# Maxima tiles 22 ahead of the weight tiles, and the maxima turned in one of their own banks at mid half unit

## The chip, the cores and the metric

One core of a Trainium2 chip runs the whole program. The metric is the device time of one execution in microseconds. TensorE, VectorE, ScalarE, GpSimd (POOL) and SyncE (SP, which here only issues DMAs) each run their own queue in order and meet at semaphores.

## What is computed

Two layers, each with an FFN half before and after its mixer. The stage that the change touches is the attention of the first layer, on 4 sequences of 1024 tokens, 16 query heads of size 8 in 4 groups that share keys and values:

```python
scores = jnp.einsum('bhqd,bhkd->bhqk', q, k) * scale
attn = jax.nn.softmax(scores, axis=-1)
out = jnp.einsum('bhqk,bhkd->bhqd', attn, v)
out = out.transpose(0, 2, 1, 3).reshape(B, S, D_MODEL)
return out @ w_o
```

The softmax subtracts each query's own maximum, so the maximum over all 1024 keys is needed before any weight.

## The kernel before

`attention_stage` (L673) works through 16 units, a unit being one sequence and one key head with its four query heads (G = 4). A unit has two half units of 512 queries (CH). Two passes are made over the scores of a unit.

Pass 1 finds the maxima. It has 32 maxima tiles a unit, 16 (TILES) a half unit. For one tile TensorE (`fill`, L811) writes two matmuls of 512 keys into one of two PSUM tiles `attend_s` (`s1_ps`, two banks each), and VectorE (`take_maximum`, L919, the reduction of L922) reduces 128 queries x 1024 keys to one column of `attend_maxima`. Semaphore `s1_max` counts reductions: a tile waits until the tile two before it is reduced.

When 16 tiles are there, VectorE negates and splits them (`split_maxima`, L925), TensorE turns them by a transpose (`turn_maxima`, L826, the matmul of L832) into PSUM, ScalarE copies them to `attend_minus_m` (`copy_maxima`, L969), and SyncE writes them with four small DMAs into extra rows of `q2` (`put_maxima`, L738, the DMAs of L744). With those rows the score matmuls of pass 2 give scores less their maximum. Semaphores `m_split`, `m_turned`, `m_copied` and `m_in` stand between.

Pass 2 goes through a half unit in 8 steps (KT, the loop over kt in `half_unit`, L880), one per 128 keys. In a step TensorE makes four score tiles (`scores`, L835, into three banks `attend_st`), ScalarE takes their exponentials (L987) into `attend_weights`, and TensorE multiplies the weights of the step before by the values (`values`, L844, L853) into `attend_pv`. The bank of a score tile is free when the exponential of the tile three before it is done. Between the scores stand two places (`between`, L869), which I call slots: slot 2 kt lies behind the first score of a step, slot 2 kt + 1 behind the third. A slot takes one maxima tile, of the next unit: pass 1 runs a whole unit (32 tiles) ahead. The turn stands behind slot 3 of each half unit, in step 1, and uses the bank of `attend_pv`; VectorE splits at the start of the half unit. The last unit has no maxima tiles to make, and its slots take the widening and projecting of the first six chunks (`widen`, `project`, L657 and L664).

The order is that of the code on each engine; nothing plans it. A half unit is written out once for the first, then four in a loop over pairs of units (L726), then three for the end. SyncE's queue holds, besides the maxima rows, the loads of q and k (L412 to L429), the send of the sums (L643) and, in front of attention, the stores of queries and keys and the load of L639.

Of the kernel before, what the change touches and what calls it, by code (L numbers as in the profile page):

```python
# [19 lines left out]
P = 128  # L20
# [34 lines left out]
def nth(n):  # L55


    return n + 1
# [614 lines left out]
def attention_stage(k, units):  # L673

    nc = k.nc
# [10 lines left out]
    SENT = 16 * G  # L688
    with ExitStack() as ctx:
# [9 lines left out]
        maxima_ps = pv_ps[0:2 * G * HT, 0:P]  # L699
# [18 lines left out]
        def following(i, n, half):  # L718

            return (i, n, 1) if half == 0 else (i, n + 1, 0)  # L720

# [88 lines left out]
        def _(pe):  # L810
# [15 lines left out]
            def turn_maxima(i, n, half):  # L826
# [4 lines left out]
                after(pe, s["o_copied"], h - 1)  # L831
                pe.transpose(maxima_ps, minus[:, :, :].rearrange("p a m -> p (a m)"), k.ident[:, :])\  # L832
# [11 lines left out]
            def values(i, n, half, kt):  # L844
                u = unit(i, n)
                pe.wait_ge(s["exp_done"], nth(u * 64 + half * 32 + kt * 4 + 4))
                if kt == 0 and exists(*following(i, n, half)[:2]):

                    pe.wait_ge(s["m_copied"], nth(u * 2 + half + 2))
                elif kt == 0:  # L850
                    pe.wait_ge(s["o_copied"], nth(u * 2 + half))
# [17 lines left out]
            def between(i, n, half, kt, tile):  # L869

                step = half * KT + kt
                if exists(i, n + 1):
                    pass1(i, n + 1, half, 2 * kt + tile)
                elif tile == 1 and 1 <= step <= 2 * attended.EARLY:
                    if step % 2:
                        widen(step // 2)
                    else:
                        project(step // 2 - 1)

            def half_unit(i, n, half, before):  # L880

                u = unit(i, n)
                if half == 0:
                    pe.wait_ge(q2_in[n % 2], nth((i + n // 2 + 1) * (16 * units.LOADS2)))
                    pe.wait_ge(s["v_ready"], nth(u + 1))
                    if exists(i, n + 1):
                        pe.wait_ge(q1_in[(n + 1) % 2], nth((i + (n + 1) // 2 + 1) * (16 * units.LOADS1)))
                    else:
                        pe.wait_ge(s["s1_max"], nth(U * 32))
                pe.wait_ge(m_in[half], nth((u + 1) * MIN))  # L890
                for kt in range(KT):
                    scores(i, n, half, kt, 0)
                    between(i, n, half, kt, 0)
                    scores(i, n, half, kt, 1)
                    scores(i, n, half, kt, 2)
                    between(i, n, half, kt, 1)
                    if kt == 1 and exists(*following(i, n, half)[:2]):
                        turn_maxima(*following(i, n, half))
# [8 lines left out]
            for half in range(2):  # L907
                for m in range(TILES):
                    if half and m == 4:
                        turn_maxima(0, 0, 0)  # L910
                    if half or m > 1:
                        pe.wait_ge(s["s1_max"], nth(half * TILES + m - 1))
# [972 lines left out]
```

## Time and profile before

| | us |
|---|---|
| median of 3 runs | 1544.24 |
| lowest, highest | 1543.66, 1546.77 |
| profiled execution, its own time | 1546.3 |
| profiled execution, span | 1544.5 |
| TensorE matmul busy in the span | 1330.9 (86%) |
| VectorE busy | 1084.7 (70%) |
| ScalarE busy | 893.5 (58%) |
| maxima fill in front of attention | 115.6 to 151.5 |
| attention stage after it | 151.5 to 841 |

The profile is of one execution; its span is the time from the first to the last recorded instruction. Matmul ends are modelled, so rows of TensorE overlap; the starts are what to go by. A row of the timeline gives start, duration, engine, line, output and inputs, the number of instructions merged into it, and in brackets the idle time before it and what ended that.

### The profile page before, as it was taken

To read this page: it belongs to the slowest core of one execution; us is meant where nothing else is said; L and a number is where in the kernel's file an instruction comes from. 1 tells how busy PE (TensorE), PEld (TensorE's weight loads), DVE (VectorE), ACT (ScalarE), POOL (GpSimd) and SP (SyncE) were. 2 spreads that over 40 slices of the span, in tenths; PEclk is the share of its full clock that TensorE was granted. 3 is DMA by queue.
4 is the path that set the end of the run, shared out by engine and by line. 5 is a ranking of instruction groups with operands and counts; after the bars stand their busy time and mean duration, and the time that the engine had idled before them with its cause. 6 is when DMAs were issued, how large, how long until landed. Compare 5 with 4: busy or idle time off the path is not lost. (4 is left out here: it accounts for less than half of the span.)

```text
span 1544.5 us, 30080 instructions
## 1 busy us (share of the span) xinstructions
PE 1330.9 (86%) x8000; PEld 777.7 (50%) x8001; DVE 1084.7 (70%) x2007; ACT 893.5 (58%) x2013; POOL 338.7 (22%) x343
## 2 busy tenths in 40 slices
PE   4787999999999999999997569879994679799991
PEld 3432333333333333333332445569994455489991
DVE  4869899998999999999972576735553766545551
ACT  5420788888888888888875544434552533245550
POOL 1250000000000000000000106734443117734444
PEclk9895899999999999999999679989997779999996
DMA  6954232322333333322110001122222001122215
GB/s 220 338 151 141 81 91 70 98 88 91 98 98 95 93 100 102 102 79 79 69 52 20 1 1 45 51 62 61 60 59 93 28 11 51 51 64 61 59 50 166
DMA packets 77574, 128.54 MB, mean 83 GB/s; under 512 B 16938, under 2 KB 54448, under 8 KB 75848
## 3 DMA queue, kind: packets, MB, share of 16 engines
q1 hardware_dynamic: 68800, 110.76, 23.9%
q0 software_dynamic: 8704, 16.93, 3.4%
q8 instruction: 34, 0.56, 0.2%
q14 instruction: 36, 0.29, 0.1%
HBM read 65.75 MB, written 62.40 MB: 83 GB/s over the span
## 5 line engine op out<-in xcount | busy, mean ns | idle before, releaser
L922 DVE TENSOR_REDUCE attend_maxima<-attend_s 128x1 f32<-128x1024 f32 x512 | 601.5, 1219 | 64.1 <-PE attend_s L816 61.4
L987 ACT ACTIVATE attend_weights<-attend_st 128x512 f32<-128x512 f32 x1024 | 531.8, 600 | 131.1 <-PE attend_st L841 128.1
L841 PE MATMUL attend_st<-mix_q,mix_k 64*128 64x512 f32 x1024 | 371.1, 448 | 3.3 <-ACT attend_weights L987 2.1
L841 PEld LDWEIGHTS attend_st<-mix_q,mix_k 64*128 64x128 f32 x1024 | 169.2, 185 | 326.9 <-ACT attend_weights L987 295.9
L816 PE MATMUL attend_s<-mix_k,mix_q 64*128 64x512 f32 x1024 | 312.0, 466 | 16.2 <-DVE attend_maxima L922 10.7
L853 PE MATMUL attend_pv<-attend_weights,attend_v 128*32 128x512 f32 x2048 | 274.2, 607 | 1.7
L1585 POOL DMA_INDIRECT results<-moe_y,moe_index x144 | 141.5, 983 | 186.9 <-DVE moe_y L1363 182.9
L1346 DVE TENSOR_TENSOR moe_hidden<-moe_silu,moe_up 128x352 f32<-128x352 f32 x144 | 75.0, 521 | 125.3 <-ACT moe_silu L1551 121.4
L1551 ACT ACTIVATE moe_silu<-moe_gate 128x352 f32<-128x352 f32 x144 | 66.7, 463 | 148.9 <-PE moe_up L1456 148.9
L816 PEld LDWEIGHTS attend_s<-mix_k,mix_q 64*128 64x128 f32 x1024 | 127.1, 191 | 47.7 <-DVE attend_maxima L922 31.9
L797 POOL COPY attend_v<-mix_values 128x256 f32 (+1 forms) x16 | 6.4, 400 | 607.3 <-PE attend_pv L853 606.1
L1479 PE MATMUL moe_down<-w_down,moe_ht 128*128 (+1 forms) x864 | 121.0, 276 | 0.1
L1479 PEld LDWEIGHTS moe_down<-w_down,moe_ht 128*128 128x128 f32 (+1 forms) x864 | 107.7, 191 | 1.3 <-issue 0.5
L1577 POOL DMA_INDIRECT regions<-recur_moe_rows,recur_moe_slot x64 | 61.7, 963 | 83.6 <-DVE recur_moe_slot L1273 65.3
L1577 POOL DMA_INDIRECT regions<-mix_moe_rows,mix_moe_slot x64 | 62.6, 979 | 55.9 <-DVE mix_moe_slot L1273 37.6
L853 PEld LDWEIGHTS attend_pv<-attend_weights,attend_v 128*32 128x32 f32 x2048 | 40.8, 108 | 66.1 <-ACT attend_weights L987 31.1
L1467 PE MATMUL moe_ht<-ident,moe_hidden 128*128 128x128 f32 (+1 forms) x432 | 71.2, 273 | 3.1 <-issue 2.1
L1353 DVE TENSOR_TENSOR moe_xt_lower<-moe_turn,moe_xt_upper 128x128 fp32r<-128x128 f32 x144 | 42.0, 292 | 39.5 <-ACT moe_xt_upper L1563 33.0
L1512 ACT ACTIVATE moe_sh_silu<-moe_gate 128x512 f32<-128x512 f32 (+1 forms) x48 | 28.6, 595 | 59.5 <-PE moe_up L1398 59.4
L1203 DVE TENSOR_TENSOR moe_sh_hidden<-moe_sh_silu,moe_up 128x512 f32<-128x512 f32 (+1 forms) x48 | 32.9, 684 | 38.4 <-ACT moe_sh_silu L1512 38.0
L1452 PE MATMUL moe_gate<-mix_upper_gate,moe_xt_upper 128*128 x144 | 59.8, 415 | 0.0
L1557 ACT ACTIVATE moe_ht<-moe_ht 128x256 f32<-128x256 f32 x144 | 54.6, 379 | 5.3 <-PE moe_ht L1467 5.0
(216 smaller groups left out, 1834.6 us busy)
## 6 DMA issues: line engine op xcount, KB each, us to landing
regions<-filler SPq DMA_DIRECT2D x58, 585.0 KB, 4.8
mix_q<-query_halves SPq DMA_DIRECT2D x64, 256.0 KB
moe_rows<-regions SPq DMA_DIRECT2D x144, 65.0 KB, 1.8
mix_q<-query_halves SPq DMA_DIRECT2D x128, 64.0 KB
query_halves<-mix_q_parts SPq DMA_DIRECT2D x16, 256.0 KB, 3.5
mix_k<-key_halves SPq DMA_DIRECT2D x64, 64.0 KB
recur_both<-results SPq DMA_DIRECT2D x4, 1024.0 KB, 9.6
output_both<-results SPq DMA_DIRECT2D x4, 1024.0 KB, 9.5
```

The costliest lines, as they stand in the source:

```text
L816: last = pe.matmul(into[:, side * CH:(side + 1) * CH], q1[n % 2][rows, half, head(r), t * P:(t + 1) * P], k1[n % 2][rows, :], start=True, ...
L841: pe.matmul(st_ps[m % BANKS][:, :], k2[n % 2][rows, kt * P:(kt + 1) * P], q2[n % 2][rows, half, g, :], start=True, stop=True).then_inc(s[" ...
L853: last = pe.matmul(pv_ps[head(r) * 32:(head(r) + 1) * 32, :], v2[n % 2][:, kt, :], weights[kt % 2][:, r, :], start=(kt == 0), stop=(kt == ...
L922: dve.reduce_max(maxima[:, half, r % 2, r // 2, t:t + 1], s1_ps[m % 2][:, :], AX.X)\
L987: act.activation(weights[kt % 2][:, r, :], st_ps[(kt * 4 + r) % BANKS][:, :], ACT.Exp, scale=SCALE)\
L1346: dve.tensor_tensor(hidden[j % 2][:, :], silu[j % 2][:, :], up_ps[j % 2][:, 0:F], ALU.mult)\
L1452: pe.matmul(out[j % 2][:, 0:F], xt_upper[j][:, :], upper, start=True, stop=False)
L1467: last = pe.transpose(ex_ht_ps[0:width, h, :], hidden[(j - 1) % 2][:, first:first + width], k.ident[:, :])
L1479: last = pe.matmul(down_ps[j % 2][:, 0:D], ht[j % 2][0:width, h, :], w["down"][0:width, ds(e, 1), h, :].rearrange("p a f -> p (a f)"), sta ...
L1551: act.activation(silu[j % 2][:, :], gate_ps[j % 2][:, 0:F], ACT.Silu).then_inc(x["ex_silu_done"], 1)
L1577: pool.indirect_dma_start(slots[:, :], bass.IndirectOffsetOnAxis(m["slot"][c][:, n:n + 1], 0), m["rows"][c][:, n, :], None).then_inc(scatt ...
L1585: pool.indirect_dma_start(results[:, :], bass.IndirectOffsetOnAxis(index[j][:, :], 0), y[j][:, :], None, bounds_check=B * T * CHOICES - 1, ...
```

## The change

The lead of pass 1 over pass 2 is cut from 32 tiles to 22 (LEAD). In front of attention 22 tiles are filled instead of 32. A slot `s` of half unit `h` now takes tile `16 h + s + 22` of the unit, or of the next one when that is past 31 (`ahead`). The last tile that a turn needs then sits in slot 9 (LAST); VectorE splits behind it. The turn stands in slot 11 (TURN), into the half of `attend_s` that the tile of slot 11 would use, and that tile waits for ScalarE's copy. The tile of slot 11 goes to slot 12, and slot 13 (CATCH_UP) takes the tiles of slots 12 and 13. ScalarE copies the turned maxima behind the four exponentials of step 5 instead of behind the first of step 1. The first turn stays in the bank of `attend_pv`. The first values of a half unit wait for the copied sums alone. Widening and projecting all move into the last half unit, over its 16 slots (`project_ahead`).

```diff
+    LEAD = 22
+    LAST = 2 * TILES - LEAD - 1
+    TURN, CATCH_UP = LAST + 2, LAST + 4
...
-        maxima_ps = pv_ps[0:2 * G * HT, 0:P]
+        maxima_ps = s1_ps[TURN % 2][0:2 * G * HT, 0:P]
+        first_maxima_ps = pv_ps[0:2 * G * HT, 0:P]
...
+        def ahead(i, n, half, slot):
+
+            tile = half * TILES + slot + LEAD
+            n += tile // (2 * TILES)
+            if exists(i, n):
+                return i, n, tile // TILES % 2, tile % TILES
...
-            def turn_maxima(i, n, half):
+            def turn_maxima(i, n, half, into):
 
                 h = unit(i, n) * 2 + half
                 pe.wait_ge(s["m_split"], nth(h + 1))
                 after(pe, s["m_copied"], h)
-                after(pe, s["o_copied"], h - 1)
-                pe.transpose(maxima_ps, minus[:, :, :].rearrange("p a m -> p (a m)"), k.ident[:, :])\
+                pe.transpose(into, minus[:, :, :].rearrange("p a m -> p (a m)"), k.ident[:, :])\
                   .then_inc(s["m_turned"], 1)
...
-                if kt == 0 and exists(*following(i, n, half)[:2]):
-
-                    pe.wait_ge(s["m_copied"], nth(u * 2 + half + 2))
-                elif kt == 0:
-                    pe.wait_ge(s["o_copied"], nth(u * 2 + half))
+                if kt == 0:
+                    after(pe, s["o_copied"], u * 2 + half)
...
+            def seek(i, n, half, slot):
+
+                tile = ahead(i, n, half, slot)
+                if tile and slot == TURN - 1 and half == 0:
+                    pe.wait_ge(q1_in[(n + 1) % 2], nth((i + (n + 1) // 2 + 1) * (16 * units.LOADS1)))
+                if tile and slot == TURN:
+                    pe.wait_ge(s["m_copied"], nth(unit(i, n) * 2 + half + 2))
+                if tile:
+                    pass1(*tile)
+
+            def between(i, n, half, slot):
+
+
+                if not exists(*following(i, n, half)[:2]):
+                    project_ahead(slot)
+                elif slot < TURN:
+                    seek(i, n, half, slot)
+                elif slot == TURN:
+                    turn_maxima(*following(i, n, half), maxima_ps)
+                elif slot < CATCH_UP:
+                    seek(i, n, half, slot - 1)
+                else:
+                    if slot == CATCH_UP:
+                        seek(i, n, half, slot - 1)
+                    seek(i, n, half, slot)
+
+            def project_ahead(slot):
+                ops = [(widen, 0)]
+                for c in range(attended.EARLY):
+                    ops += [(widen, c + 1), (project, c)] if c + 1 < attended.EARLY else [(project, c)]
+                for n, (op, c) in enumerate(ops):
+                    if slot == n * 2 * KT // len(ops):
+                        if n == 0:
+                            pe.wait_ge(s["s1_max"], nth(U * 32))
+                        op(c)
...
                 for kt in range(KT):
                     scores(i, n, half, kt, 0)
-                    between(i, n, half, kt, 0)
+                    between(i, n, half, 2 * kt)
                     scores(i, n, half, kt, 1)
                     scores(i, n, half, kt, 2)
-                    between(i, n, half, kt, 1)
-                    if kt == 1 and exists(*following(i, n, half)[:2]):
-                        turn_maxima(*following(i, n, half))
+                    between(i, n, half, 2 * kt + 1)
                     scores(i, n, half, kt, 3)
...
             def half_unit(i, n, half, before):
-                if exists(*following(i, n, half)[:2]):
-                    split_maxima(*following(i, n, half))
-                if exists(i, n + 1):
-                    for m in range(TILES):
-                        take_maximum(i, n + 1, half, m)
...
+                for slot in range(TILES):
+                    tile = ahead(i, n, half, slot)
+                    if tile:
+                        take_maximum(*tile)
+                    if slot == LAST and exists(*following(i, n, half)[:2]):
+                        split_maxima(*following(i, n, half))
...
-                        if kt == 1 and r == 0 and exists(*following(i, n, half)[:2]):
-                            copy_maxima(*following(i, n, half))
+                    if kt == TURN // 2 and exists(*following(i, n, half)[:2]):
+                        copy_maxima(*following(i, n, half), maxima_ps)
```

How it moves instructions on TensorE, first the kernel before, first half unit, from the first maxima tile of step 1 to the first score of step 2. In the rows `attend_s<-mix_k,mix_q` is a matmul of a maxima tile (two to a tile), `attend_st` a score, `attend_pv<-attend_weights` the values, `ident,attend_minus` the turn; in brackets the semaphores waited for.

```order
L816 MATMUL attend_s<-mix_k,mix_q 128x512 [waits attend_s1_max]
L816 MATMUL attend_s<-mix_k,mix_q 128x512
L841 MATMUL attend_st<-mix_q,mix_k 128x512 [waits attend_exp_done] x2
L816 MATMUL attend_s<-mix_k,mix_q 128x512 [waits attend_s1_max]
L816 MATMUL attend_s<-mix_k,mix_q 128x512
L832 MATMUL attend_pv<-ident,attend_minus 32x128 [waits attend_m_copied,attend_m_split]
L841 MATMUL attend_st<-mix_q,mix_k 128x512 [waits attend_exp_done]
L853 MATMUL attend_pv<-attend_weights,attend_v 32x512 [waits attend_m_copied,attend_exp_done]
L853 MATMUL attend_pv<-attend_weights,attend_v 32x512 x3
L841 MATMUL attend_st<-mix_q,mix_k 128x512 [waits attend_exp_done]
```

The changed kernel on TensorE, first half unit, from the turn in step 5 to the second tile of slot 13 in step 6:

```order
L844 MATMUL attend_s<-ident,attend_minus 32x128 [waits attend_m_copied,attend_m_split]
L853 MATMUL attend_st<-mix_q,mix_k 128x512 [waits attend_exp_done]
L862 MATMUL attend_pv<-attend_weights,attend_v 32x512 [waits attend_exp_done]
L862 MATMUL attend_pv<-attend_weights,attend_v 32x512 x3
L853 MATMUL attend_st<-mix_q,mix_k 128x512 [waits attend_exp_done]
L829 MATMUL attend_s<-mix_k,mix_q 128x512 [waits attend_s1_max,attend_m_copied]
L829 MATMUL attend_s<-mix_k,mix_q 128x512
L853 MATMUL attend_st<-mix_q,mix_k 128x512 [waits attend_exp_done] x2
L829 MATMUL attend_s<-mix_k,mix_q 128x512 [waits attend_s1_max]
L829 MATMUL attend_s<-mix_k,mix_q 128x512
L829 MATMUL attend_s<-mix_k,mix_q 128x512 [waits attend_s1_max]
L829 MATMUL attend_s<-mix_k,mix_q 128x512
```

What moved: the turn went from behind a tile in step 1 to the place of a tile in step 5; the tile behind it waits for the copy as well, and two tiles stand back to back ahead of the fourth score of step 6.

## Rows read from the trace of the kernel before

**Rows 1.** Busy us by stretch: PE, PEld, DVE, ACT, POOL, PEclk, DMA share, GB/s
```profile
115.00:152.00 37.00, 25.62 (x66) 9.47 (x66) 35.47 (x34) 1.55 (x2) 1.33 (x3) 0.50 0.48 141
152.00:163.00 11.00, 11.00 (x41) 4.45 (x40) 8.24 (x10) 6.55 (x13) 0.00 (x0) 0.50 0.15 37
163.00:789.00 626.00, 623.70 (x3821) 243.24 (x3821) 565.68 (x533) 509.98 (x1006) 5.61 (x14) 1.00 0.30 91
789.00:832.00 43.00, 41.54 (x228) 16.30 (x220) 21.21 (x41) 29.80 (x57) 0.00 (x0) 1.00 0.02 5
```

**Rows 2.** Timeline of TensorE, one step in the middle of a half unit
```profile
755.01 0.49 PE L841 MATMUL attend_st<-mix_q,mix_k 64*128 64x512 f32 x1
...
755.60 0.59 PE L816 MATMUL attend_s<-mix_k,mix_q 64*128 64x512 f32 x2
756.19 0.50 PE L841 MATMUL attend_st<-mix_q,mix_k 64*128 64x512 f32 x1
756.62 1.06 PE L853 MATMUL attend_pv<-attend_weights,attend_v 128*32 128x512 f32 x8
757.61 0.50 PE L841 MATMUL attend_st<-mix_q,mix_k 64*128 64x512 f32 x1
```

**Rows 3.** Timeline of ScalarE in that step
```profile
755.54 2.07 ACT L987 ACTIVATE attend_weights<-attend_st 128x512 f32<-128x512 f32 x4 [0.53 <-PE attend_st L841]
```

**Rows 4.** Who waited for whom: us in total, times, longest
```profile
PEld attend_st L841 <- ACT attend_weights L987: 295.9, 457, 1.7
```

**Rows 5.** Timeline of VectorE in that step, and the reductions in all (ns min/median/max)
```profile
755.78 2.35 DVE L922 TENSOR_REDUCE attend_maxima<-attend_s 128x1 f32<-128x1024 f32 x2 [0.24 <-PE attend_s L816]
...
L922 DVE TENSOR_REDUCE attend_maxima<-attend_s x512: 1210/1215/1227, 116.5 to 788.8; 128x1 f32<-128x1024 f32 x171
```

**Rows 6.** Timeline of SyncE's DMA issues in front of attention
```profile
142.47 2.77 SPq L744 DMA_DIRECT2D mix_q<-attend_minus_m  x4
```

**Rows 7.** The page's DMA issues: count, KB each, us to landing
```profile
moe_rows<-regions SPq DMA_DIRECT2D x144, 65.0 KB, 1.8
```

**Rows 8.** Timeline of TensorE: a maxima tile of the fill, and the first score
```profile
139.65 0.79 PE L816 MATMUL attend_s<-mix_k,mix_q 64*128 64x512 f32 x2 [0.34 <-DVE attend_maxima L922]
...
151.55 0.62 PE L841 MATMUL attend_st<-mix_q,mix_k 64*128 64x512 f32 x1
```

**Rows 9.** Timeline of TensorE: turns in the second and in the 29th half unit
```profile
180.48 0.28 PE L832 MATMUL attend_pv<-ident,attend_minus 128*32 128x128 f32 x1
...
750.13 0.53 PE L816 MATMUL attend_s<-mix_k,mix_q 64*128 64x512 f32 x2
750.59 0.28 PE L832 MATMUL attend_pv<-ident,attend_minus 128*32 128x128 f32 x1
750.80 0.50 PE L841 MATMUL attend_st<-mix_q,mix_k 64*128 64x512 f32 x1
```

**Rows 10.** Timeline of VectorE at a split, and of ScalarE's copy after it
```profile
747.39 0.17 DVE L931 TENSOR_SCALAR attend_minus<-attend_maxima 128x16 fp32r<-128x16 f32 x1
747.60 0.18 DVE L933 SCALAR_TENSOR_TENSOR attend_minus<-attend_maxima,attend_minus 128x16 fp32r<-128x16 f32 x1
...
751.00 0.27 ACT L977 ACTIVATE attend_minus_m<-attend_pv 32x128 f32<-32x128 f32 x1 [0.34 <-PE attend_pv L832]
```

**Rows 11.** Timeline of TensorE in the last unit: first scores of steps, one widening
```profile
790.24 0.70 PE L841 MATMUL attend_st<-mix_q,mix_k 64*128 64x512 f32 x3 [0.61 <-issue]
...
800.03 0.73 PE L841 MATMUL attend_st<-mix_q,mix_k 64*128 64x512 f32 x3
800.69 1.12 PE L657 MATMUL attend_s<-mix_q_parts,mix_k_parts 16*128 16x512 f32 x2
...
806.33 0.73 PE L841 MATMUL attend_st<-mix_q,mix_k 64*128 64x512 f32 x3
...
834.24 0.73 PE L841 MATMUL attend_st<-mix_q,mix_k 64*128 64x512 f32 x3
...
836.91 0.73 PE L841 MATMUL attend_st<-mix_q,mix_k 64*128 64x512 f32 x3
```

More of the change, by code:

```diff
@@ L867, in project @@
                 attended.project(pe, units.w, c, out_ps[c % 2]).then_inc(s["out_ready"], 1)
-            def between(i, n, half, kt, tile):
-                step = half * KT + kt
-                if exists(i, n + 1):
[L873 to L878, printed above, removed]
+            def seek(i, n, half, slot):
[28 more added lines that the diff above has]
+                        op(c)
             def half_unit(i, n, half, before):
@@ L885, in half_unit @@
                     pe.wait_ge(s["v_ready"], nth(u + 1))
[L886 to L889, printed above, removed]
                 pe.wait_ge(m_in[half], nth((u + 1) * MIN))
@@ L906, in _ @@
             pe.wait_ge(q1_in[0], nth(16 * units.LOADS1))
-            for half in range(2):
-                for m in range(TILES):
[L909 to L912, printed above, removed]
-                    fill(0, half, m, s1_ps[m % 2])
+            for tile in range(LEAD):
+                if tile > 1:
+                    pe.wait_ge(s["s1_max"], nth(tile - 1))
+                fill(0, tile // TILES, tile % TILES, s1_ps[tile % 2])
+                if tile == TILES + 2:
+                    turn_maxima(0, 0, 0, first_maxima_ps)
             run(pe, half_unit)
@@ L936, in half_unit @@
             def half_unit(i, n, half, before):
-                if exists(*following(i, n, half)[:2]):
-                    split_maxima(*following(i, n, half))
-                if exists(i, n + 1):
-                    for m in range(TILES):
-                        take_maximum(i, n + 1, half, m)
-            for half in range(2):
-                for m in range(TILES):
-                    take_maximum(0, 0, half, m)
-                if half == 0:
+                for slot in range(TILES):
[4 more added lines that the diff above has]
+                        split_maxima(*following(i, n, half))
+            for tile in range(LEAD):
+                take_maximum(0, 0, tile // TILES, tile % TILES)
+                if tile == TILES - 1:
                     split_maxima(0, 0, 0)
@@ L967, in copy_sums, with copy_maxima @@
                 act.activation(o_sb[half][:, :], pv_ps[:, :], ACT.Copy).then_inc(s["o_copied"], 1)
-            def copy_maxima(i, n, half):
+            def copy_maxima(i, n, half, source):
                 u = unit(i, n)
@@ L976, in copy_maxima @@
                     after(act, m_in[1], u * MIN)
-                act.activation(minus_m[:, :], maxima_ps, ACT.Copy).then_inc(s["m_copied"], 1)
+                act.activation(minus_m[:, :], source, ACT.Copy).then_inc(s["m_copied"], 1)
             def half_unit(i, n, half, before):
@@ L988, in half_unit @@
                            .then_inc(s["exp_done"], 1)
[L989 to L990 removed]
+                    if kt == TURN // 2 and exists(*following(i, n, half)[:2]):
+                        copy_maxima(*following(i, n, half), maxima_ps)
                     if kt == 0 and before:
                         copy_sums(i, *before)
[L994 removed]
+            copy_maxima(0, 0, 0, first_maxima_ps)
             run(act, half_unit)
```

1 line of the change is left out of this document (removed).

## The prediction

> **What bounds the kernel now.** Read the busy times by stretch first [rows 1]. From 152 to 841 us the attention stage runs; in its long middle (163 to 789) TensorE is marked busy for 99.6% of the time at the full clock (granted 1.00), ScalarE for 81% and VectorE for 90%. That looks like a TensorE bound, but the next view says otherwise. Take one step of a half unit apart (a step is one pass of the kt loop: four score tiles, the fourth behind two pairs of maxima matmuls, then the values of the step before). It is repeated every 2.60 us: first score at 0, second pair of maxima matmuls at 0.59, fourth score at 1.18, values at 1.61, next step at 2.60 [rows 2]. The fourth score goes into the PSUM bank of the first, so it waits for the first exponential. The four exponentials begin at 0.53 and take 2.07 together [rows 3]; the fourth score starts 0.65 after the first of them. The waits by partner confirm it: the score weight loads waited 295.9 us, 457 times, for ScalarE's exponentials [rows 4]. So the step is a ring of latencies, first score, first exponential, fourth score, values, next first score, and the two pairs of maxima matmuls lie in the gap in it. They are free only while they fit into that gap.
>
> VectorE is almost as tight. Its first reduction of a step starts at 0.77 and two take 2.35 [rows 5], so it is done with a step's maxima 0.52 us into the next step. The second pair of that step, at 0.59, reuses the bank of the second reduction: 0.07 us of room.
>
> **The change, part by part.** All offsets below are from the start of a step; steps of a half unit are numbered 0 to 7, slots (places for a maxima tile) 0 to 15, so step 5 has slots 10 and 11, step 6 has 12 and 13.
>
> Front. The fill in front of attention loses ten maxima tiles (32 to 22), each 1.13 us there. By itself that would be 11.3 us. But the first scores also need the rows with the maxima, which SyncE copies with four DMAs. Their issue begins at 142.47 and takes 2.77 us [rows 6], because SyncE stands before that for the stores of queries and keys, which the change does not touch. The fourth issue starts near 144.6. The nearest small transfer with a landing time took 1.8 us from issue to landing [rows 7], which gives 146.4. Before, the first score ran at 151.55 and the maxima tile 21, the last of the new fill, was filled at 139.65 [rows 8]. So TensorE now waits from about 140.4 to 146.4, and the gain is 151.55 - 146.4 = 5.1 us. Bounds: nothing gained if the rows came only at 151.5, at most 11.3 if they were there already; the row on the four issues excludes both ends by a wide margin.
>
> The Trainium skill, "DMA: Bandwidth & Descriptors", section "Anatomy of one DMA — SWDGE (gpsimd) path", puts a fixed cost of about 2.0 us on a DMA until its semaphore counts. By it the start would be 146.6 and the gain 4.9, an estimate that the sum does not use.
>
> Step 1. The turn of the maxima (one transpose) leaves it. It took from 750.59 to the next score at 750.80, 0.21 us. Turn to turn, 27 half units took 750.59 - 180.48 = 570.11, 21.12 each, which is 0.32 over eight steps of 2.60 [rows 9]; some of that is ScalarE's copy of the sums, which stays. I take -0.21, bounds 0 and -0.32.
>
> Step 5. In slot 11 the turn now stands in place of a pair of maxima matmuls. It waits for the split of the maxima on VectorE, which follows the reduction of slot 9. That reduction ends at 0.52; the split can start right behind it, and its end lay 0.39 behind its start (747.39 to 747.78) [rows 10]. So the turn starts at about 1.0, not at 0.59, and the fourth score queued behind it at 1.22 instead of 1.18: +0.04. This wait is covered by the wait for the first exponential, which is there anyway; without that cover it would be 0.4.
>
> Step 6, first half. The maxima tile of slot 11 was pushed to slot 12 and goes into the bank that the turn used, so it waits until ScalarE has copied the turned maxima. The copy stands behind all four exponentials of step 5, done at 2.60, and takes 0.27 [rows 3, 10]: 2.87. Step 6 began at 2.64, so the tile starts 0.24 into step 6 instead of 0.01.
>
> Step 6, second half. Slot 13 holds two maxima tiles, to catch up. The first finds its bank free long ago. The second needs the bank of the tile that was filled at 0.24. Tile to reduction is 0.76 (0.01 to 0.77), a reduction is 1.22 [rows 5], so it is free at 2.22, and TensorE goes on near 2.3. In its queue behind that wait stand the fourth score, the values of step 5 and all of step 7, and ScalarE waits for them. From a second pair to what follows it took 0.46 (750.13 to 750.59) [rows 9]: the fourth score starts at 2.75 instead of 1.18. Step 6 is **1.57 us longer**. VectorE has nothing to do in that time either: it finished slot 10 at about 2.1 of step 5 and starts slot 11 at 1.0 of step 6, a hole of 1.5 us made by the order. Nothing gives this back: step 7 is again a ring of 2.60, its pairs find VectorE (slots 12 and 13 reduced at 3.4 and 4.6) in time, and so does the next half unit.
>
> Sum for a half unit: -0.21 + 0.04 + 1.57 = +1.40. It applies to the 30 half units that have tiles in slots 11 to 15 (all of units 0 to 14): **+42.0 us**. Bounds for one half unit: as low as -0.2 if the second tile's wait were hidden, as high as 1.9 if the copy came half a microsecond later.
>
> The rows of maxima. Their four DMAs are issued from the new copy on, 2.9 us after the start of step 5; issue of 2.8 and 1.8 less the length of one issue (0.7) put the landing at 6.8. The next half unit begins at 2.64 + 4.17 + 2.60 = 9.4. It is met with 2.6 us to spare, so no term. In front of the send of sums and of the loads SyncE's queue only gets emptier, as these are issued earlier in the half unit; loads for q1 may now start a half unit earlier.
>
> Tail. Before, widening and projecting took one place in each of 12 of 16 steps: two steps with one each took 806.33 - 800.03 = 6.30, so 0.48 more each than a step without (836.91 - 834.24 = 2.67) [rows 11]. That is 5.8 us. Now all 12 stand in the last 8 steps: four steps with one (+0.48, 1.9 us) and four with two. A second one adds at most its whole time on TensorE, 1.12 for a widening, so +1.60 each, 6.4 us. The last projection also waits about 0.7 us for VectorE, which does one chunk after the other. Together 9.0, so +3.2. The 0.61 us that TensorE stood idle at 790.24 for the last reduction goes [rows 11]: **+2.6 us**, bounds 0 and 5. The ten maxima tiles that moved into the last unit lie in the gap of the ring: nothing.
>
> Total: -5.1 + 42.0 + 2.6 = +39.5. The profiled execution had a time of 1546.3 with a span of 1544.5; the median of the three runs was 1544.24, 2 us less. The differences hold for either, so I add to the median: **1583.7 us**.
>
> **The rivals.** First, slot 13's wait is hidden, for instance because the second maxima tile is filled while TensorE would wait for the exponential anyway. Then a half unit changes by -0.21 + 0.04 + about 0.1, and the sum is -2 - 5.1 + 2.6, so 1539.7: faster. It speaks against it that the wait ends at 2.3 and the fourth score could go at 1.18; it would take the reduction of slot 11 to start 1.1 us earlier. It wins if the copy were ahead of the exponentials or the fill of slot 11 did not wait.
>
> Second, the clock falls. The rows show 0.50 (1.2 GHz) in the fill and in the first 11 us of attention [rows 1]; At half the clock the part of the ring that TensorE sets, 1.42 us from the fourth score to the next first one [rows 2], doubles. If the new hole of about 1 us in step 6 cost one such step per half unit, that is 30 x 1.4 = 42 us more: 1626. Against it: from 789 to 832 TensorE was busy 41.5 of 43 us, 97% [rows 1], with idle spells of 0.5 to 0.6 us, and the granted clock stayed 1.00; the half unit of the forecast would be as busy, 95%.
>
> The Trainium skill, "TensorE: Matmul & The Clock Gate", section "What's actually happening", says that the throttled state is the default and activity releases it. By that rule gaps work for this rival; the row of the tail shows gaps that did not bring it about.
>
> Third, the rows of maxima land late, because transfers that SyncE issued earlier still run. It decides from 2.6 us on; each us above costs 31 us. With 2 us more than that (62 us) the time is 1646. The DMA share was 0.30 [rows 1], so there is room.
>
> Fourth, it does what it says and both parts cancel within 3 us: this would take a step 6 only 0.3 us longer.
>
> **How the numbers follow.** Forecast 0.80, hidden wait 0.09, clock 0.04, late rows 0.04, cancelled 0.03. A measurement of this kernel tells about 0.2% (3 us) from no change. Faster is 0.09, same 0.03, slower 0.88. Within the forecast the price of step 6 is least certain: with +0.7 a half unit the time is 1563, with +1.9 it is 1599. The range is 1562 to 1600 and holds the forecast; the others, 0.20, lie outside.
>
> **What would show it.** In the changed profile: first score near 146.4; maxima reductions in front only 22; turns 22.5 us apart; in every half unit one step of about 4.2 us with a gap on TensorE that a maxima reduction ends, and a hole of 1.5 us on VectorE just ahead of it. Wrong if the weight loads of maxima tiles do not wait more for VectorE than before, if turns stay 21.1 apart, or if waits at a half unit's first score appear.

## The result and the profile after

| | before | after |
|---|---|---|
| median of 4 runs each, us | 1545.51 | 1570.46 |
| lowest, highest | 1543.66, 1547.50 | 1569.78, 1571.47 |
| profiled execution, its own time | 1546.3 | 1569.78 |
| profiled execution, span | 1544.5 | 1568.0 |

The changed kernel takes 1.0157 times as long, 95% interval 1.0142 to 1.0171. Slower was right and the time lies in the range, but 13 us under the 1583.7 that I gave: the price of step 6 was set too high.

From the first scores of half units in the two traces, the 23.5 us between the spans lie here:

| part | before | after | difference |
|---|---|---|---|
| start to the first score | 151.55 | 145.44 | -6.11 |
| first half unit (0) | 25.20 | 23.68 | -1.52 |
| half units 1 to 28 | 591.28 | 619.60 | +28.32 (1.01 each) |
| half unit 29 | 22.21 | 22.40 | +0.19 |
| last unit, to the last copy of sums | 50.51 | 53.74 | +3.23 |
| from there to the end | 703.70 | 703.09 | -0.61 |

The page's costliest groups after the change, TensorE and VectorE in attention:

```profile
L949 DVE TENSOR_REDUCE attend_maxima<-attend_s 128x1 f32<-128x1024 f32 x512 | 602.3, 1220 | 98.6 <-PE attend_s L829 98.6
...
L853 PE MATMUL attend_st<-mix_q,mix_k 64*128 64x512 f32 x1024 | 368.8, 444 | 10.0 <-DMA mix_q<-attend_minus_m 5.3
L829 PE MATMUL attend_s<-mix_k,mix_q 64*128 64x512 f32 x1024 | 304.4, 457 | 38.6 <-DVE attend_maxima L949 33.2
L853 PEld LDWEIGHTS attend_st<-mix_q,mix_k 64*128 64x128 f32 x1024 | 169.9, 185 | 319.7 <-ACT attend_weights L1014 285.1
```

The view of waits by partner, after (us in total, times, longest):

```profile
PEld attend_st L853 <- ACT attend_weights L1014: 285.1, 431, 0.9
...
PEld attend_s L829 <- DVE attend_maxima L949: 57.1, 52, 1.6
```

Before, from the page and from the same view:

```profile
L922 DVE TENSOR_REDUCE attend_maxima<-attend_s 128x1 f32<-128x1024 f32 x512 | 601.5, 1219 | 64.1 <-PE attend_s L816 61.4
...
L816 PE MATMUL attend_s<-mix_k,mix_q 64*128 64x512 f32 x1024 | 312.0, 466 | 16.2 <-DVE attend_maxima L922 10.7
```

```profile
PEld attend_s L816 <- DVE attend_maxima L922: 31.9, 56, 1.6
```

The work is the same: 512 reductions, of 1.22 us each. What grew is waiting, and on both sides: VectorE waited 98.6 us for maxima tiles (61.4 before), and TensorE stood before maxima tiles for 33.2 us (10.7 before) until a reduction was done; the weight loads of these tiles waited 57.1 us (31.9 before). The wait for exponentials, the ring of the kernel before, hardly moved, from 295.9 to 285.1 us [rows 4].

Busy times by stretch, after (us, PE, PEld, DVE, ACT, POOL, granted clock, DMA share, GB/s): the wait in front, the middle, the first and the second half of the last unit.

```profile
139.50:145.40 5.90, 0.65 (x2) 0.14 (x2) 2.06 (x2) 0.00 (x0) 0.00 (x0) 0.50 0.14 44
168.00:811.00 643.00, 612.79 (x3750) 239.32 (x3749) 555.95 (x524) 501.16 (x989) 5.61 (x14) 1.00 0.29 87
811.00:832.40 21.40, 19.88 (x121) 7.29 (x117) 19.18 (x15) 17.20 (x35) 0.00 (x0) 1.00 0.24 70
832.40:862.00 29.60, 29.17 (x152) 12.78 (x148) 11.77 (x32) 16.78 (x31) 0.00 (x0) 1.00 0.02 3
```

Against [rows 1] TensorE fell from 99.6% busy in the middle to 95%, and the granted clock stayed at 1.00 (2.4 GHz). Most of this idle 5%, 0.87 of about 1.04 us a half unit, is one gap in step 6. Timeline of TensorE from the turn in step 5 to the start of step 7, after:

```profile
338.17 0.28 PE L844 MATMUL attend_s<-ident,attend_minus 128*32 128x128 f32 x1
338.38 0.49 PE L853 MATMUL attend_st<-mix_q,mix_k 64*128 64x512 f32 x1
338.81 1.07 PE L862 MATMUL attend_pv<-attend_weights,attend_v 128*32 128x512 f32 x8
339.80 0.49 PE L853 MATMUL attend_st<-mix_q,mix_k 64*128 64x512 f32 x1
340.02 0.51 PE L829 MATMUL attend_s<-mix_k,mix_q 64*128 64x512 f32 x2
340.35 0.40 PE L853 MATMUL attend_st<-mix_q,mix_k 64*128 64x512 f32 x2
340.58 0.40 PE L829 MATMUL attend_s<-mix_k,mix_q 64*128 64x512 f32 x2
341.85 0.50 PE L829 MATMUL attend_s<-mix_k,mix_q 64*128 64x512 f32 x2 [0.87 <-DVE attend_maxima L949]
342.19 0.39 PE L853 MATMUL attend_st<-mix_q,mix_k 64*128 64x512 f32 x1
342.51 1.07 PE L862 MATMUL attend_pv<-attend_weights,attend_v 128*32 128x512 f32 x8
343.51 0.49 PE L853 MATMUL attend_st<-mix_q,mix_k 64*128 64x512 f32 x1
```

VectorE in the same stretch, then ScalarE:

```profile
337.73 0.17 DVE L958 TENSOR_SCALAR attend_minus<-attend_maxima 128x16 fp32r<-128x16 f32 x1
...
338.07 1.23 DVE L949 TENSOR_REDUCE attend_maxima<-attend_s 128x1 f32<-128x1024 f32 x1
340.57 3.49 DVE L949 TENSOR_REDUCE attend_maxima<-attend_s 128x1 f32<-128x1024 f32 x3 [1.28 <-PE attend_s L829]
```

```profile
339.62 0.26 ACT L1004 ACTIVATE attend_minus_m<-attend_s 32x128 f32<-32x128 f32 x1
340.33 1.58 ACT L1014 ACTIVATE attend_weights<-attend_st 128x512 f32<-128x512 f32 x3 [0.44 <-PE attend_st L853]
342.62 0.60 ACT L1014 ACTIVATE attend_weights<-attend_st 128x512 f32<-128x512 f32 x1 [0.72 <-PE attend_st L853]
```

Read the three together, with step 6 starting at 339.80. The tile of slot 11 is filled at 0.22, the first of slot 13 at 0.78. VectorE had nothing to do for 1.28 us and starts on slot 11's at 0.77; 1.22 later its bank is free, and the second tile of slot 13 goes in at 2.05 after a gap of 0.87. Only then come the fourth score (2.39), the values (2.71) and step 7 (3.71). ScalarE's last exponential waits 0.72 for that score. Before, the step was 2.60 [rows 2].

The front, TensorE's last fill and first score and SyncE's issue of the rows of maxima, after:

```profile
139.35 0.80 PE L829 MATMUL attend_s<-mix_k,mix_q 64*128 64x512 f32 x2 [0.34 <-DVE attend_maxima L949]
145.44 0.76 PE L853 MATMUL attend_st<-mix_q,mix_k 64*128 64x512 f32 x1 [5.30 <-DMA mix_q<-attend_minus_m]
```

```profile
141.40 2.77 SPq L757 DMA_DIRECT2D mix_q<-attend_minus_m  x4
```

TensorE waits 5.30 us for these rows, as the prediction had it.

### The profile page after: what moved, and what is told of

Its sections match the earlier page's. It is cut to its first block and busy times, and to the rows that moved or that the text cites. A ratio compares the mean times of both kernels' runs of the same rounds, so it can differ in the third digit from the quotient of the medians.

```text
span 1568.0 us, 30067 instructions
## 1 busy us (share of the span) xinstructions
PE 1321.3 (84%) x8000; PEld 775.6 (49%) x8001; DVE 1085.8 (69%) x2007; ACT 893.7 (57%) x2013; POOL 338.7 (22%) x343
## 5 line engine op out<-in xcount | busy, mean ns | idle before, releaser
L949 DVE TENSOR_REDUCE attend_maxima<-attend_s 128x1 f32<-128x1024 f32 x512 | 602.3, 1220 | 98.6 <-PE attend_s L829 98.6
L829 PE MATMUL attend_s<-mix_k,mix_q 64*128 64x512 f32 x1024 | 304.4, 457 | 38.6 <-DVE attend_maxima L949 33.2
L853 PEld LDWEIGHTS attend_st<-mix_q,mix_k 64*128 64x128 f32 x1024 | 169.9, 185 | 319.7 <-ACT attend_weights L1014 285.1
L829 PEld LDWEIGHTS attend_s<-mix_k,mix_q 64*128 64x128 f32 x1024 | 125.4, 189 | 71.4 <-DVE attend_maxima L949 57.1
```

The lines of the kernel that those rows point to most:

```text
L829: last = pe.matmul(into[:, side * CH:(side + 1) * CH], q1[n % 2][rows, half, head(r), t * P:(t + 1) * P], k1[n % 2][rows, :], start=True, ...
L853: pe.matmul(st_ps[m % BANKS][:, :], k2[n % 2][rows, kt * P:(kt + 1) * P], q2[n % 2][rows, half, g, :], start=True, stop=True).then_inc(s[" ...
L949: dve.reduce_max(maxima[:, half, r % 2, r // 2, t:t + 1], s1_ps[m % 2][:, :], AX.X)\
```

## The experiments

Each run was compared with runs of the kernel before on the same chip. Two theories stood against each other: that the half unit grows because the second tile of slot 13 waits for the reduction of slot 11's tile, and that it grows for another reason (the wait for the copy of the turned maxima, the turn itself, the shorter lead).

**The double slot, two slots later.**

```diff
-    TURN, CATCH_UP = LAST + 2, LAST + 4
+    TURN, CATCH_UP = LAST + 2, LAST + 6
```

> The changed kernel with the catch-up (two maxima tiles in one slot) in slot 15 instead of slot 13; slots 12 to 14 hold the tiles of slots 11 to 13. Theory (the long step is the wait of the second tile of the double slot for the reduction of the tile before it): step 6 falls from 3.71 to about 2.8 us, since only the wait for the copy is left in it, and step 7 becomes the long one, 3.6 to 3.8 us; turns stay 22.1 us apart; time 1570, within 3 us. Rival (the long step comes from the copy of the turned maxima and from the use of their bank): step 6 stays at 3.7 and step 7 at 2.6. Second rival (VectorE recovers 0.26 us of its hole in each step, so a later catch-up is cheaper): step 7 is below 3.4 and the time falls by 8 us or more.

Measured: 1571.65 us, ratio 1.0191 [1.0145, 1.0238]. In half units 1 to 28 step 6 is now 2.60 to 2.62 and step 7 is 3.70 to 3.72. VectorE in steps 6 (from 363.59) and 7 (from 366.20) of a half unit of this kernel, then TensorE at the second tile of the double slot:

```profile
364.37 2.35 DVE L949 TENSOR_REDUCE attend_maxima<-attend_s 128x1 f32<-128x1024 f32 x2 [1.40 <-PE attend_s L829]
366.98 3.49 DVE L949 TENSOR_REDUCE attend_maxima<-attend_s 128x1 f32<-128x1024 f32 x3 [0.25 <-PE attend_s L829]
```

```profile
368.25 0.51 PE L829 MATMUL attend_s<-mix_k,mix_q 64*128 64x512 f32 x2 [0.86 <-DVE attend_maxima L949]
```

The price goes where the double slot goes, with the same gap of 0.86 ended by a reduction. In step 6 the hole on VectorE is still there (1.40) and so is the tile that waits for the copy, and the step takes 2.61: neither costs anything by itself.

**The copy of the turned maxima earlier**, behind the second exponential of step 5 instead of the fourth.

```diff
-                    if kt == TURN // 2 and exists(*following(i, n, half)[:2]):
-                        copy_maxima(*following(i, n, half), maxima_ps)
+                        if kt == TURN // 2 and r == 1 and exists(*following(i, n, half)[:2]):
+                            copy_maxima(*following(i, n, half), maxima_ps)
```

> The changed kernel with ScalarE's copy of the turned maxima behind the second exponential of step 5 instead of behind the fourth. Theory: the tile of slot 11 is then filled at 0.01 of step 6 instead of 0.17, its reduction and the second tile of slot 13 come 0.17 earlier, step 6 falls to about 3.55 us, and the time by 4 to 5 us to 1566; the copy holds up the third exponential of step 5 by 0.2 us at most, which costs nothing, as the ring does not pass it. Rival (the copy costs ring time wherever it stands): step 5 grows by what step 6 gives, and the time stays at 1570.

Measured: 1568.57 us, ratio 1.0169 [1.0136, 1.0201], and a step 6 of 3.71 still. Timeline of TensorE and of VectorE at the start of such a step 6 (337.81):

```profile
337.81 0.50 PE L853 MATMUL attend_st<-mix_q,mix_k 64*128 64x512 f32 x1
337.81 0.72 PE L829 MATMUL attend_s<-mix_k,mix_q 64*128 64x512 f32 x2
```

```profile
338.58 3.49 DVE L949 TENSOR_REDUCE attend_maxima<-attend_s 128x1 f32<-128x1024 f32 x3 [1.29 <-PE attend_s L829]
```

The tile starts 0.22 earlier than in the changed kernel and its reduction at 0.77, as there. The two matmuls of the tile end at 0.72 here (0.72 long) and at 0.73 there (0.22 + 0.51): a pair that begins late beside the first score takes less long. Ends of matmuls are modelled, but the start of the reduction, 0.77 in both, is recorded. My expectation, which had the wait for the copy in it, missed. The 1.9 us in the median are not from step 6: in the profiled run, whose span is 1.5 us shorter, the first half unit took 22.32 instead of 23.68, as the clock rose 3.6 us after the first score instead of 6.7. Where the other executions gained, no trace shows.

**The reduction of slot 11's tile halved**, to 512 of its 1024 keys (its maxima are then wrong).

```diff
-            def take_maximum(i, n, half, m):
+            def take_maximum(i, n, half, m, columns=T):
...
-                dve.reduce_max(maxima[:, half, r % 2, r // 2, t:t + 1], s1_ps[m % 2][:, :], AX.X)\
+                dve.reduce_max(maxima[:, half, r % 2, r // 2, t:t + 1], s1_ps[m % 2][:, 0:columns], AX.X)\
...
-                        take_maximum(*tile)
+                        take_maximum(*tile, CH if slot == TURN else T)
```

> The changed kernel, but the maxima tile of slot 11 (filled in slot 12) is reduced over 512 of its 1024 keys, so that its maximum is that of half the keys only; all else as it is. A reduction of 1024 columns takes 1.22 us, so one of 512 should take about 0.68. Theory: the second tile of slot 13 waits for exactly this reduction, so step 6 falls by about 0.54 us to 3.2, the turns are 21.6 us apart, and the time falls by some 16 us to 1554. Rival (the wait is for the copy, or for the tile of slot 10): step 6 stays at 3.7 and the time at 1570.

Measured: 1556.52 us, ratio 1.0068 [1.0048, 1.0089]. Step 6 fell by 0.53, to 3.18. TensorE at the second tile of slot 13 in such a step (from 356.06), and VectorE's three reductions from slot 11's tile on:

```profile
357.59 0.50 PE L829 MATMUL attend_s<-mix_k,mix_q 64*128 64x512 f32 x2 [0.34 <-DVE attend_maxima L949]
```

```profile
356.85 2.96 DVE L949 TENSOR_REDUCE attend_maxima<-attend_s 128x1 f32<-128x512 f32 x3 [1.40 <-PE attend_s L829]
```

The tile goes in at 1.53 instead of 2.05, the gap before it is 0.34 instead of 0.87. The three reductions take 2.96 instead of 3.49, 0.53 less: what is taken from the reduction is taken from the step. 30 times 0.53 are 15.9 us; the span shrank by 11.9 only, as its last half unit took 33.2 instead of 27.1 us to the start of its last step, at a lower clock (the last section).

**The same reduction over 64 keys.**

```diff
...
-                        take_maximum(*tile)
+                        take_maximum(*tile, 64 if slot == TURN else T)
```

> The changed kernel with the tile of slot 11 reduced over 64 of its 1024 keys (its maxima are wrong; the fill and all counts stay). Over 512 keys step 6 fell by 0.53 us, as much as the reduction did. My theory: 1.11 us of step 6 are the wait for this reduction and, below it, the work that TensorE has to issue in that step: three pairs of maxima matmuls, four scores and the values. The reduction would take about 0.15 and be over at 0.95; the second pair of slot 13 then goes right behind the first (0.78 + 0.44 = 1.22 or a little later), the fourth score at about 1.6 and the next step at 1.6 + 1.32 = 2.9 to 3.0: a half unit of 21.3 to 21.4. If the wait for the reduction were all of the price, step 6 would be 2.60 and the half unit 21.0; if something else in the double slot were most of it, step 6 would stay at about 3.2.

Measured: 1544.18 us, ratio 0.9984 [0.9971, 0.9996]. TensorE in step 6 (from 353.23), and VectorE's reduction:

```profile
353.94 0.85 PE L829 MATMUL attend_s<-mix_k,mix_q 64*128 64x512 f32 x4
354.63 0.39 PE L853 MATMUL attend_st<-mix_q,mix_k 64*128 64x512 f32 x1
...
355.95 0.50 PE L853 MATMUL attend_st<-mix_q,mix_k 64*128 64x512 f32 x1
```

```profile
354.01 0.22 DVE L949 TENSOR_REDUCE attend_maxima<-attend_s 128x1 f32<-128x64 f32 x1 [1.40 <-PE attend_s L829]
```

The four matmuls of slot 13 go in one row, and step 6 takes 2.71 to 2.72, less than the 2.9 to 3.0 that I expected. So 1.00 of its 1.11 us goes with the reduction; the third tile itself costs 0.11 at most, since most of its work fits into the gap of the ring. With this wait gone, all the rest of the change comes to a small gain: this is the first rival, the hidden wait, brought about by force. Its last half unit even had steps of 5.25 and 5.39 where the changed kernel has 4.38 and 3.16, 3.1 us more, with a granted clock of 0.60 from 805 to 810.

**A lead of 26** (turn in slot 7, double slot 9).

```diff
-    LEAD = 22
+    LEAD = 26
```

> The changed kernel with a lead of 26 maxima tiles instead of 22: 26 are filled in front of attention, the turn stands in slot 7 (step 3) and the catch-up in slot 9 (step 4). Theory for the front: the first score is set by SyncE's four DMAs of the maxima rows, so it stays at about 145.4 us, with TensorE idle ahead of it for about 0.8 us instead of 5.3. For the clock there are two views: if the idle spell ahead of the first score had no part in the earlier rise of the clock, the first half unit stays at 23.7 us and the time at 1570; if it had, the first half unit goes back towards the 25.2 of the kernel before, and the time is 1571.5. The long step moves from 6 to 4 at the same 3.7 us, whatever the lead: if the lead itself set the price, it would change by more than 0.2.

Measured: 1569.91 us, ratio 1.0175 [1.0142, 1.0208]. Step 4 takes 3.71, half units 1 to 28 take 22.04 to 22.22. The first score:

```profile
145.73 0.76 PE L853 MATMUL attend_st<-mix_q,mix_k 64*128 64x512 f32 x1 [0.90 <-DMA mix_q<-attend_minus_m]
```

Four more tiles in front cost 0.3 us only, and the double slot costs the same two steps earlier. The size of the lead sets nothing but where the double slot stands.

**The tail alone**: the kernel before, with its widening and projecting in the last half unit, as after the change.

```diff
-                elif tile == 1 and 1 <= step <= 2 * attended.EARLY:
-                    if step % 2:
-                        widen(step // 2)
-                    else:
-                        project(step // 2 - 1)
+                elif half:
+                    project_ahead(2 * kt + tile)
...
```

> The kernel before, with one part of the change alone: the 12 operations of widening and projecting stand over the 16 slots of the last half unit, as in the changed kernel, instead of one in each of the steps 1 to 12 of the last unit. Working of the forecast: steps with two operations about 4.2 us against 3.15 with one, so 3.2 us more for the last unit. From the changed kernel's profile (steps with two of 4.42): 3 to 4 us more, time 1549. Rival (the tail costs nothing, as other work hides it): within 1 us of the kernel before.

Measured: 1554.2 us, ratio 1.0086 [1.0048, 1.0124], above the 1549 that I expected. In the profiled run (1549.73) the last unit, to the last copy of sums at 845.14, took 55.31 us, 4.80 more than before. Its last half unit has steps of 5.04 and 4.06 where the changed kernel has 4.38 and 3.16; without these 1.6 us the tail costs 3.2, as in the changed kernel. The granted clock was 0.68 from 815 to 820 us, in these steps. The median lies another 4.5 us above the profiled run. The two slowest executions (1570.03 and 1571.10) had the lowest granted clock over the whole run, 0.913 and 0.916 against 0.929 in the profiled one; where in the kernel it was lower, no trace shows.

**The changed kernel with the same work over 20 slots instead of 16.**

```diff
-                if not exists(*following(i, n, half)[:2]):
-                    project_ahead(slot)
+                if not exists(i, n + 1) and (half or slot > TURN):
+                    project_ahead(half * TILES + slot - TURN - 1)
...
-                    if slot == n * 2 * KT // len(ops):
+                    if slot == n * 20 // len(ops):
...
+                            pe.wait_ge(s["m_copied"], nth(U * 2))
```

> The changed kernel, with the twelve widenings and projections spread over the last 20 slots (from slot 12 of the last unit's first half) instead of the last 16. Two fewer steps hold two of them, so by my prices (+1.60 for a second one, less 0.48 for a single one elsewhere) the tail becomes 2.2 us shorter: last half unit some 28.5 us instead of 30.8, the one before it about 22.3, and the time 1568. If a step with two costs no more than two steps with one, it stays at 1570.

Measured: 1573.86 us (1569.94 to 1581.87), ratio 1.0170 [1.0152, 1.0188]. I had expected 1568. Nothing was gained, and the profiled run was the slowest of them. TensorE at the first widening, and the stretches around it:

```profile
828.45 1.09 PE L657 MATMUL attend_s<-mix_q_parts,mix_k_parts 16*128 16x512 f32 x2 [1.15 <-DVE mix_q_parts L653]
```

```profile
825.00:830.00 5.00, 3.74 (x16) 1.19 (x16) 5.00 (x3) 2.53 (x6) 0.00 (x0) 1.00 0.02 6
830.00:835.00 5.00, 5.00 (x15) 1.49 (x16) 2.05 (x2) 2.30 (x5) 0.00 (x0) 0.60 0.01 1
835.00:840.00 5.00, 5.00 (x20) 2.40 (x19) 2.15 (x6) 1.55 (x3) 0.00 (x0) 0.50 0.00 0
```

TensorE asked for the sums' reciprocals, which VectorE starts behind the last split, 1.15 us too early. About 2.5 us after that the clock fell to 1.2 GHz (0.50), until about 858 us, and the steps took 5.73 or 5.74. I had priced the spreading by TensorE's rows alone.

**A lead of 30 on the kernel before**: two tiles less in front, the turn in its old place, no double slot.

```diff
+    LEAD = 30
+    LAST = 2 * TILES - LEAD - 1
...
+                    if step == 1:
+                        pe.wait_ge(s["s1_max"], nth(U * 32))
...
```

> The kernel before with a lead of 30 maxima tiles instead of 32, its turn where it was (step 1, bank of the values): 30 tiles are filled in front, VectorE splits behind the tile of slot 1, no slot takes two tiles. The two tiles that move go into the last unit, where the slots have room. Expected if the lead by itself costs nothing in the ring and only a double slot does: half units of 21.1 us as before or up to 0.1 more, since the split is now a few tenths of a us ahead of the turn; first score 2.3 us earlier; time 1543, 2 to 3 us under the kernel before. Rival (any shorter lead makes TensorE wait for VectorE): half units of 21.4 us or more and a time over 1550.

Measured: 1553.44 us, ratio 1.0052 [1.0035, 1.0068], where I had expected 1543. The first score came at 148.74 and the ring stayed as it was, but the last unit lost more than that:

```profile
792.52 2.04 PE L657 MATMUL attend_s<-mix_q_parts,mix_k_parts 16*128 16x512 f32 x2 [3.56 <-DVE mix_q_parts L653]
```

Two maxima tiles and the split have moved into the last unit, ahead of the reciprocals, and the widening in step 1 waits 3.56 us for them (0.26 before). Step 1 takes 9.17 instead of 3.74. The wait is not all of that: this widening took 2.04 where the one of [rows 11] took 1.12, and the granted clock was 0.57 from 795 to 800 us.

**The same with widening and projecting in steps 4 to 15** of the last unit instead of 1 to 12.

```diff
-                elif tile == 1 and 1 <= step <= 2 * attended.EARLY:
-                    if step == 1:
+                elif tile == 1 and step >= 4:
+                    if step == 4:
...
-                    if step % 2:
-                        widen(step // 2)
+                    if step % 2 == 0:
+                        widen(step // 2 - 2)
                     else:
-                        project(step // 2 - 1)
+                        project((step - 5) // 2)
```

> The kernel before with a lead of 30 tiles (turn in its old place and bank, no slot with two tiles), as in the experiment before it, and the twelve widenings and projections in steps 4 to 15 of the last unit instead of 1 to 12, so that VectorE's two reciprocals (6.55 us, begun 2.9 us into the unit) are done before TensorE asks for them. My theory: the cost of the run with a lead of 30 was only the wait of 3.56 us for the first reciprocal and the slow steps behind it, so the last unit shows no step over 3.3 us, the last copy of the sums comes 2.4 to 3.2 us before that of the kernel before (837.5 to 838.4), and the time is 1542 to 1543, below the kernel before by 0.15 to 0.2%. Rival: the last step with two projections' worth of work behind it, or the front, holds the gain back, and the time is that of the kernel before, 1545.

Measured: 1540.37 us (1539.02 to 1540.95), ratio 0.9960 [0.9946, 0.9974]: faster than both kernels, and more so than the 0.15 to 0.2% that I expected. VectorE and TensorE in the last unit (from 785.95):

```profile
789.42 6.55 DVE L653 RECIPROCAL mix_q_parts<-mix_q_parts 128x512 f32<-128x512 f32 x2
```

```profile
149.14 0.62 PE L850 MATMUL attend_st<-mix_q,mix_k 64*128 64x512 f32 x1
...
796.65 0.73 PE L850 MATMUL attend_st<-mix_q,mix_k 64*128 64x512 f32 x3
797.31 1.12 PE L657 MATMUL attend_s<-mix_q_parts,mix_k_parts 16*128 16x512 f32 x2
```

The reciprocals are done at 795.97, the first widening comes at 797.31 and waits for nothing. Of the 5.9 us between the spans 2.41 are the front, 1.28 the first half unit, 0.69 the half unit before the last unit and 0.97 the last unit; the kernel before had steps of 3.35, 3.74 and 3.42 around there that are gone. About 0.6 lie after attention.

## Why the prediction was right, and where it was not

**The bound.** Right: the ring of latencies of [rows 2], not TensorE's share of 99.6%. With 0.11 of a third tile's work visible in the step, the room in the ring is even larger than the rows let one see.

**Front**, -5.1 forecast. It measured -6.11, and SyncE's four DMAs ended it, as said. 1.07 of it is that their issue began earlier, at 141.40 instead of 142.47 [rows 6]; I had said that nothing before it changes. From the fourth issue (141.40 + 2.77 - 0.69 = 143.48) to the first score it took 1.96 us, where I took 1.8 from [rows 7]. The fixed cost of about 2.0 us in the Trainium skill, "DMA: Bandwidth & Descriptors", section "Anatomy of one DMA — SWDGE (gpsimd) path", agrees with that, though it is worded for DMAs of GpSimd and these are SyncE's. Not foreseen: the first half unit was another 1.52 us shorter, although its step 6 is 1.04 longer. Its first step fell from 2.45 to 1.94, and the granted clock was at 1.00 from about 152 us on, 6.7 us after the first score, where it had stood at 0.50 until 163, 11.6 us after it [rows 1]. In the experiments with the changed front and full reductions this half unit took from 22.32 us (clock up 3.6 us after the first score) to 24.25 (8.7 us). A long wait ahead isn't needed for that, as it was 22.35 with the idle time in front down to 0.90.

**Steps 1 and 5.** -0.21 and +0.04 forecast. In half units 1 to 28 step 1 is 2.69 to 2.78 (before 2.75 to 2.97), step 5 is 2.62 to 2.72. Right within 0.1; the turn began at 1.00 of the step, as said.

**Step 6**, +1.57 forecast, +1.11 measured. This is the term that was mis-sized; its mechanism was right. Its parts: the tile of slot 11, filled at 0.24 behind the copy, would be reduced from 1.00; it was filled at 0.22 and reduced from 0.77, so 0.24 of the sum stood for a wait that costs nothing, which moving the double slot and moving the copy both show. From the second tile to the fourth score 0.34 instead of 0.45, and from that score to the next step 1.32 instead of 1.42: the two are 0.2 more. I had taken these latencies from steps in which more instructions stand around them. Together 0.46, and times 30 that is 13.8 us. That the forecast lay 13.2 above the median is not the same sum, and the nearness of the two is partly luck: between the spans the forecast of +39.5 was 16.0 too high. Beside these 13.8, 1.0 is the front, 2.5 the rest of the first half unit and 0.6 the time after attention, less 2.0 for steps 1 and 5 of half units 1 to 28, which were each a few hundredths dearer than I said. The medians hide 2.7 of the 16.0, as the one I added to lay 2.1 below the profiled execution and the new one lies 0.7 above its own. The reduction as the releaser, the hole on VectorE (1.28, forecast 1.5) and one such step in each half unit were as said.

**Rows of maxima.** Right: no wait at a later half unit's first score. All DMA waits before scores sum to 5.3 us, the one in front.

**Tail**, +2.6 forecast. Its -0.61 stands at the end of half unit 29 and came as said (step 7 went from 3.35 to 2.67). The other +3.2 are the last unit, which measured +3.23, but that closeness is luck: two errors of 0.9 us cancel. After the change a step with one operation takes 3.13 to 3.16 (+0.48, as said), but one with two takes 4.38 to 4.43 where I had 4.27, and the last step is 1.46 longer where I had about 1.2. Before it, steps 1 and 2 of the last unit took 3.74 and 3.42, the first with the turn and a wait of 0.26 for the reciprocals in it, where I had priced both at 3.15. The experiment on the tail alone gave +4.8, 1.6 of them in the steps at a lower clock.

**The rivals.** The hidden wait did not come by itself; made by a small reduction it gave 1544.18, 2.9 us under the kernel before on the same chip, where the rival had 4.5, and 3.1 us were lost there in the tail at a lower clock. The clock did not fall in step 6: granted 1.00 throughout the middle. But it can fall in the last unit, in the experiments above, and I had taken the row of 789 to 832 [rows 1] as a sign that gaps there are harmless.

**The signs.** Turns came 22.15 us apart on average (forecast 22.5, and 21.1 if wrong), and the weight loads of maxima tiles waited more for VectorE, 57.1 us instead of 31.9, as said. The long step is 3.71 and not about 4.2.

## What to carry to other kernels

When two pieces of work for a double-buffered consumer are put into one place of a producer's queue, write down the consumer's clock times: the second piece waits until the consumer is through with the buffer, and all that stands behind it in the queue waits too, however much room the average shows. A wait that a neighbouring latency covers must be taken out of such a sum, not added. And if work is moved to the end of a stage, look at what each engine must have done before it: here the reciprocals on VectorE turned a gain of 3 us in front into a loss (a wait of 3.56 us, and a lower clock after it), and moving the dependent work three steps later gave it back.

## What the runs showed of the hardware

The granted clock fell in the last unit in several traces: with a lead of 30 after a gap of 3.56 us, over 20 slots after one gap of 1.15 us, with TensorE busy for 3.74 of 5 us (the rows above), and with 64 keys reduced after a stretch busy for 4.49 of 5 us. The busy time does not tell a trace with a fall from one without: the changed kernel and the one with the double slot two slots later, whose last half units begin 1.6 us apart, show the same 4.26 and 4.49 of 5 us from 825 to 835, and then:

```profile
835.00:840.00 5.00, 5.00 (x31) 1.94 (x30) 1.50 (x6) 3.35 (x8) 0.00 (x0) 1.00 0.07 15
```

in the changed kernel, but

```profile
835.00:840.00 5.00, 5.00 (x17) 1.45 (x16) 0.69 (x1) 2.71 (x6) 0.00 (x0) 0.79 0.00 0
```

in the other. A fall cost 1.6 us (tail alone) to 6.1 us (512 keys), and more with the work over 20 slots, where the last unit took 65.4 us instead of 53.7, the wait of 1.15 us among them. The Trainium skill, "TensorE: Matmul & The Clock Gate", section "A second HAM failure mode: psum-queue depth-cycling", tells of short idle spells between groups of matmuls that let the clock go back and forth; of that, these traces show a fall after short idle spells, once in a last unit, and no going back and forth there. What decides in which execution it happens was not tried.

The other surprise is small and was worth 7 us in the forecast: two matmuls that began 0.22 us late beside a score let the reduction that waits for them start at the same 0.77 us of the step as two that began with the score, so VectorE saw nothing of the delay.
